# Constants in three parts, a first norm of half the batches, and the last inverse roots on VectorE

**Trace summary.** One profiled execution on the slowest core, in us unless ns is written; L12 is line 12 of the kernel. 1 busy time (PEld: TensorE's weight loads), 2 busy tenths in 40 slices (PEclk: granted clock), 3 DMA queues, 4 the chain that ended last, 5 costly groups with the idle time before them and its releaser, 6 DMA issues.

```text
span 2839.5 us, 53958 instructions
## 1 busy us (share of the span) xinstructions
PE 2283.3 (80%) x18477; PEld 1619.5 (57%) x18477; DVE 1997.0 (70%) x4497; ACT 1601.8 (56%) x4030; POOL 1260.9 (44%) x1143
## 2 busy tenths in 40 slices
PE   4999999999999999499888888888870466666673
PEld 3776766777777776377666666766660233333331
DVE  4677777767777776478888888888852366666664
ACT  2555555555555555166667666676651465566653
POOL 1001110001100110002777777777778577777777
PEclk9999999999999999598888887888775687888877
DMA  3322323223232232001211121111111233332221
GB/s 89 100 81 81 89 82 93 82 81 90 84 92 81 81 89 75 30 13 36 55 39 41 39 51 38 32 33 42 29 17 18 59 92 84 85 86 73 62 62 29
DMA packets 211237, 178.31 MB, mean 63 GB/s; under 512 B 104151, under 2 KB 189382, under 8 KB 211031
## 3 DMA queue, kind: packets, MB, share of 16 engines
q1 hardware_dynamic: 176151, 158.92, 20.4%
q0 software_dynamic: 34880, 16.62, 3.1%
HBM read 114.99 MB, written 73.50 MB: 66 GB/s over the span
## 4 chain that ended last, share of the span: by engine, by line
PE 39%; issue 22%; POOL 21%; DVE 9%; DMA 5%; ACT 3%; POOLq 1%; SPq 0%; DVEq 0%; ACTq 0%
PE PS L563 34%; POOL slots_scratch L1244 16%; POOL out L1274 4%; DMA out<-OE,IDX 4%; PE PS L633 2%; ACT S L982 1%; PE PS L612 1%; POOL rr L1258 1%; DVE QT L1764 1%; DVE QT L1761 1%; DVE QT L1763 1%; DVE OE L1765 1%; PE PS L617 1%; DVE QT L1754 1%; DVE QT L1758 1%
## 5 line engine op out<-in xcount | busy, mean ns | idle before, releaser
L1244 POOL DMA_INDIRECT slots_scratch<-ROW,SLOT x432 | 536.1, 1241 | 129.6 <-issue 129.6
L1274 POOL DMA_INDIRECT out<-OE,IDX x436 | 457.9, 1050 | 151.7 <-issue 117.4
L1334 DVE SCALAR_TENSOR_TENSOR TS<-S,PA 128x448 f32<-128x448 f32 x448 | 269.1, 621 | 126.8 <-ACT S L982 126.5
L982 ACT ACTIVATE S<-PS,b2c 128x448 f32<-128x448 f32 (+1 forms) x560 | 316.5, 628 | 66.3 <-PE PS L563 64.6
L563 PE MATMUL PS<-WQ,XNT 64*119 64x128 f32 x2592 | 297.4, 336 | 19.4
L982 ACT ACTIVATE RX<-R 126x64 f32<-126x64 f32 x436 | 156.3, 429 | 265.1 <-DMA WE<-experts_scratch 265.1
L1231 POOL COPY XB<-XNt 77x128 f32<-77x128 f32 x96 | 50.1, 522 | 575.7 <-PE PS L563 481.5
L563 PEld LDWEIGHTS PS<-WQ,XNT 64*119 64x119 f32 x2592 | 220.5, 214 | 106.6 <-PE PS L563 70.5
L563 PE MATMUL PS<-H,w2c 64*128 64x224 f32 x2240 | 279.5, 376 | 0.0
L1218 POOL TENSOR_TENSOR strs<-st,halfneg 77x8 f32<-77x8 f32 (+1 forms) x25 | 42.1, 1685 | 453.0 <-DVE st L1307 453.0
L563 PE MATMUL PS<-TS,w3c 128*64 128x224 f32 x2240 | 231.4, 353 | 0.0
(11 more groups left out here) (236 smaller groups left out, 5164.7 us busy)
## 6 DMA issues: line engine op xcount, KB each, us to landing
PA<-in_x_pad SPq DMA_DIRECT2D x224, 145.0 KB, 2.9
PB<-in_x_pad SPq DMA_DIRECT2D x224, 116.0 KB, 2.8
WE<-experts_scratch SPq DMA_DIRECT2D x109, 193.5 KB
slots_scratch<-zeros SPq DMA_DIRECT2D x96, 178.5 KB, 2.8
R<-slots_scratch SPq DMA_DIRECT2D x109, 133.9 KB
X<-h_scratch SPq DMA_DIRECT2D x16, 803.2 KB
out<-ROW SPq DMA_DIRECT2D x16, 803.2 KB
h_scratch<-OT SPq DMA_DIRECT2D x112, 112.0 KB, 1.9
```

The costliest lines, as they stand in the source:

```text
L982: return nc.scalar.activation(o, i, f, **kw)
L1244: gp.indirect_dma_start(out=slots_d[:, :], out_offset=bass.IndirectOffsetOnAxis(ap=SLOT[par][:, j:j + 1], axis=0), in_=ROW[par][:, j, :], ...
L1274: gp.indirect_dma_start(out=out_rows, out_offset=bass.IndirectOffsetOnAxis(ap=IDX[q][:, k4:k4 + 1], axis=0), in_=OE[q][:, k4, :], in_offse ...
L1334: ve.scalar_tensor_tensor(TS[0:m, c, :].rearrange("p (r w) -> p r w", w=HW), S[0:m, c, :].rearrange("p (r w) -> p r w", w=HW), 1.0, views( ...
```

**Old kernel.**

| what | value |
|---|---|
| time, median of 3 runs | 2845.67 us (2843.72 to 2846.6) |
| profiled execution: its own time, its span | 2841.59 us, 2839.5 us |
| busy share PE, DVE, ACT, POOL | 80%, 70%, 56%, 44% |
| chain that ended last, by engine | PE 39%, issue 22%, POOL 21%, DVE 9%, DMA 5%, ACT 3% |
| of it by line | PE L563 34%, POOL scatter into slots (L1244) 16%, POOL scatter into out (L1274) 4%, POOL rr (L1258) 1% |
| POOL scatters into slots, L1244 | 432, mean 1241 ns |
| POOL scatters into out, L1274 | 436, mean 1050 ns |

**Task.**

```python
x = input_weight * emb_table[tokens] + position_weight * table[pos_ids]      # text, 16 x 77 x 64
for l in range(6):
    xn = layernorm(x, ln1_w[l], ln1_b[l])         # the first of these is the "first norm"
    x = x + softmax(xn xn^T * scale + bias) xn    # 8 heads
    x = x + gelu(layernorm(x) @ w1[l] + b1[l]) @ w2[l] + b2[l]
h = concat([conv_gate(images), layernorm(x)])     # 16 x (3136 + 77) x 64
h = h + linear_attention(layernorm(h))            # ends in an rms norm: out / |out| * g * 8
xn = layernorm(h)                                 # its inverse root is rr3, that of the rms norm rr2
expert = argmax(xn @ gate_w + gate_b)
h = h + prob * relu(xn @ w1[expert] + b1) @ w2[expert] + b2     # 8 experts, with a capacity
```

**Patch.** The constants become three lists with a semaphore each: ten for the text, nine for the images (two ahead of the first tile's load, seven behind it), and the rest behind the second tile's load. Embedding and first norm are made for batches 0 to 7, and the norm for batches 8 to 15 inside the first tiles' steps, as later norms are. Scalings of the attention's constants move to the first stage's last tiles. In the second stage, for the last two batches, VectorE makes the inverse roots by an integer start and three Newton steps; for one of them (`b == NB`) ScalarE squares 18 of 27 chunks and VectorE nine. In the third stage SyncE reads the first four tiles' numbers and loads their weights ahead of the wait for the last scatters.

```diff
+        text_consts = [(posi[:], pos_ids), (vocab[:], vocab_d), (toki[:], x_txt), (tabs[:], table_d), (embs[:], emb), (iws[:, 0:1], iw),
+                       (iws[:, 1:2], pw), (lnw[:, 2, :], ln1w[0]), (lnw[:, 3, :], ln1b[0]), (ident[:], ident_d)]
+        image_consts = [(w1c[:], tw1), (b1c[:], tb1), (w2c[:], tw2), (b2c[:], tb2), (hmask[0:C, :], hmask_d[:, 0:HEADS // 2]),
+                        (hmask[C:P, :], hmask_d[:, HEADS // 2:HEADS]), (bias_t[:], bias_d), (w3c[:], tw3), (b3c[:], tb3)]
...
+        MOST_ACT = 18
+        def is_last(b):
+            return isinstance(b, int) and b >= NB
...
         def _(sp):
-            for dst, src in consts:
-                sp.dma_start(dst, src).then_inc(z["consts"], 16)
+            for dst, src in text_consts:
+                sp.dma_start(dst, src).then_inc(z["t_consts"], 16)
...
+            for dst, src in image_consts[0:2]:
+                sp.dma_start(dst, src).then_inc(z["i_consts"], 16)
             load_tile(0, 0, 0)
+            for dst, src in image_consts[2:]:
+                sp.dma_start(dst, src).then_inc(z["i_consts"], 16)
             load_tile(1, 1, 0)
+            for dst, src in consts:
+                sp.dma_start(dst, src).then_inc(z["consts"], 16)
...
+            firsts = [tile_number(q) for q in range(4)]
+            for q in range(4):
+                load_experts(firsts[q], q)
             for par in range(2):
                 sp.wait_ge(scat[par], 16 * CH * (NB // 2) + 16)
             for q in range(4):
-                load_r(q, q)
+                load_rows(firsts[q], q)
...
         # TensorE
-            pe.wait_ge(z["consts"], ALL_CONSTS)
+            pe.wait_ge(z["t_consts"], TEXT_CONSTS)
             pe.wait_ge(z["emb_oh"], 1)
...
+            embed(0)
+            embed(1)
+            pe.wait_ge(z["i_consts"], IMAGE_CONSTS)
...
         # ScalarE, second stage
                     if post1 and g == 6:
                         act.wait_ge(z["p_ms"], b)
-                        square_h2(1 - par, 0, 7)
+                        square_h2(1 - par, 0, 7 if b < NB else MOST_ACT)
...
         # GpSimd, second stage
             def batch(b, par, grp=True, pre=True, post1=True, post2=True):
-                if post1:
+                if post1 and not is_last(b):
                     pool.wait_ge(z["p_ss"], b)
                     gp.tensor_tensor(rr2[:, :], vv2[:, :], halfneg[0:CP, 0:CH], ALU.pow).then_inc(z["p_pow"], 1)
                 if post2:
                     pool.wait_ge(z["p_slot"], b - 1)
                     scatter(b - 2, par, range(0, MOST))
-                if post1:
+                if post1 and not is_last(b + 1):
                     pool.wait_ge(z["p_v3"], b)
                     gp.tensor_tensor(rr3[:, :], vv3[:, :], halfneg[0:CP, 0:CH], ALU.pow).then_inc(z["p_pw3"], 1)
...
         # VectorE, start
-            dve.wait_ge(z["consts"], ALL_CONSTS)
+            dve.wait_ge(z["t_consts"], TEXT_CONSTS)
...
+            one_hot(0)
+            one_hot(1)
             dve.wait_ge(z["emb_mm"], 1)
...
+            embedded(0)
+            ln_centre(0, 0, GB)
+            embedded(1)
+            dve.wait_ge(z["i_consts"], IMAGE_CONSTS)
+            ve.tensor_scalar(w3c[:, :, :], w3c[:, :, :], 0.5, None, ALU.mult)
+            ve.tensor_scalar(b2c[:, :], b2c[:, :], 0.5, None, ALU.mult).then_inc(z["dinit"], 1)
+            ln_variance(0, 0, GB)
+            ln_scale(0, 2, 0, GB)
...
         # VectorE, second stage
+            def inverse_root(o, v):
+                n = nt[:, 0:CH]
+                tail.after(ve.tensor_scalar(o.bitcast(I32), v.bitcast(I32), 1, None, ALU.logical_shift_right))
+                tail.after(ve.tensor_scalar(o.bitcast(I32), o.bitcast(I32), -1.0, MAGIC, ALU.mult, ALU.add))
+                for _ in range(3):
+                    tail.after(ve.tensor_tensor(n, o, o, ALU.mult))
+                    tail.after(ve.scalar_tensor_tensor(n, n, -0.5, v, op0=ALU.mult, op1=ALU.mult))
+                    tail.after(ve.scalar_tensor_tensor(o, n, 1.5, o, op0=ALU.add, op1=ALU.mult))
...
+                        if is_last(b):
+                            tail.after(o)
+                            inverse_root(rr3[:, :], vv3[:, :])
+                        else:
+                            o.then_inc(z["p_v3"], 1)
...
+                        if is_last(b):
+                            tail.after(o)
+                            inverse_root(rr2[:, :], vv2[:, :])
+                        else:
+                            o.then_inc(z["p_ss"], 1)
...
+                        if is_last(b):
+                            rest = SQ3[:, MOST_ACT:CH, :]
+                            shape = [CP, CH - MOST_ACT, C]
+                            tail.after(ve.tensor_tensor(rest, row1[:, MOST_ACT:CH, 0:C],
+                                                        bc(ms[:, MOST_ACT:CH].unsqueeze(2), shape), ALU.add))
+                            tail.after(ve.tensor_tensor(rest, rest, rest, ALU.mult))
+                            tail.after(ve.reduce_sum(vv3[:, MOST_ACT:CH], rest, AX))
```

More of the change, by code:

```diff
@@ L272, in early_fusion @@
         TILEI = sb("TILEI", [CP, 1], I32)
-        names = """consts zeroed dinit
+        names = """consts t_consts i_consts zeroed dinit
             pa_in0 pa_in1 conv_done relu_done gate_mm tanh_done prod_done mix_mm mix_out mt_done mt_tr st0 st1 h_text
@@ L282, in early_fusion @@
             p_lg p_d p_ex p_rt p_tri p_slot p_es p_t2 p1 p2 o_st s_sc0 s_sc1 crd
-            e_in0 e_in1 e_in2 e_in3 e_x e_xt e_xc e_h e_hm e_ym e_yc e_yb e_y e_o ed wpk u_count u_mm ud u_out u_st e_s0 e_s1 e_s2 e_s3""".split()
+            e_in0 e_in1 e_in2 e_in3 e_x e_xt e_xc e_h e_hm e_ym e_yc e_yb e_y e_o ed tl wpk u_count u_mm ud u_out u_st e_s0 e_s1 e_s2 e_s3""".split()
         z = {n: sem(n) for n in names}
@@ L299, in early_fusion @@
                   (gout_s[:, 0:C], gout), (gate_s[:], gate), (BD[:], bd_d), (TRI[:], tri_d), (KEEP[:], keep_d), (DESC[:], desc_d),
-                  (TKN[:], tokn_d), (PLACE[:], vocab_d[0:CP, :]), (lnw[:, 2, :], ln1w[0]), (lnw[:, 3, :], ln1b[0])]
+                  (TKN[:], tokn_d), (PLACE[:], vocab_d[0:CP, :])]
+        TEXT_CONSTS, IMAGE_CONSTS = 16 * len(text_consts), 16 * len(image_consts)
         ALL_CONSTS = 16 * len(consts)
@@ L463, in _ @@
                     if n == HALF_STEPS - 1:
-                        sp.wait_ge(z["ln_out"], 4 * l + 1)
+                        sp.wait_ge(z["ln_out"], 4 * l + 2)
                         for half in range(2):
@@ L489, in _ @@
                 store_tile(i, n % 2, n, GROUPS - 1)
-            sp.wait_ge(z["ln_out"], 4 * LAYERS + 1)
+            sp.wait_ge(z["ln_out"], 4 * LAYERS + 2)
             sp.dma_start(h_d.rearrange("(b n) c -> n b c", b=NB)[IMG:N, :, :], XNt[:, :, :]).then_inc(z["h_text"], 16)
@@ L521, in _, with tile_number, load_experts, load_rows @@
                 store_h(b, b % 2)
[L524 to L529, removed]
+            def tile_number(i):
+                return sp.value_load(used_d[bass.ds(i, 1), 0:1], min_val=0, max_val=E * TILES_E - 1)
+            def load_experts(tile, q):
+                sp.dma_start(WE[q][:, :], experts_d[tile // TILES_E]).then_inc(e_in[q], 16)
+            def load_rows(tile, q):
                 sp.dma_start(R[q][:, :, :].rearrange("p j c -> p (j c)"),
@@ L532, in load_r @@
                              ).then_inc(e_in[q], 16)
-                sp.dma_start(WE[q][:, :], experts_d[e]).then_inc(e_in[q], 16)
+            def load_r(i, q):
+                tile = tile_number(i)
+                sp.wait_ge(z["e_o"], i - 3)
+                load_rows(tile, q)
+                load_experts(tile, q)
             sp.wait_ge(z["wpk"], 80)
@@ L641, in text_values, with embed @@
                 last.then_inc(z["pv_done"], 1)
-            pe.wait_ge(z["consts"], ALL_CONSTS)
+            def embed(g):
+                pe.wait_ge(z["emb_oh"], g + 1)
+                for b in range(GB * g, GB * g + GB):
+                    last = mm(PS[0:SEQ, 1 + g, C * (b - GB * g):C * (b - GB * g) + C], tokf[:, SEQ * b:SEQ * b + SEQ], embs[:, :])
+                last.then_inc(z["emb_mm"], 1)
+            pe.wait_ge(z["t_consts"], TEXT_CONSTS)
             pe.wait_ge(z["emb_oh"], 1)
             for c in range(8):
[L647 to L651, removed]
+                mm(PS[0:SEQ, 3, 0:C], poh[:, c, :], tabs[:, c, :], start=(c == 0), stop=(c == 7))
+            embed(0)
+            embed(1)
+            pe.wait_ge(z["i_consts"], IMAGE_CONSTS)
             def ffn_turn(k, g):
-                wait_first(z["ln_out"], k * 2 + 2)
+                wait_first(z["ln_out"], k * 2 + 3)
                 for m in range(4):
@@ L729, in _ @@
             conv(0, 0, 1)
+            pe.wait_ge(z["embd"], 4)
             half_layers(pe, step)
+            pe.wait_ge(z["consts"], ALL_CONSTS)
             K = 2 * LAYERS - 1
@@ L1018, in chain_tanhs @@
                 gelu(k, 0)
-            act.wait_ge(z["consts"], ALL_CONSTS)
```

(110 more changed lines are left out.)

4 lines of the change are left out of this document (1 added, 3 removed).

**Outcome.** The edit saved 1.3% of the run time.

The changed kernel takes 2808.11 us (median of 4 runs, 2802.99 to 2816.1), the kernel before 2844.69 us (4 runs, 2843.6 to 2846.6). The ratio is 0.9873, with a 95% interval of 0.9849 to 0.9897: 36.6 us faster. The two profiled executions have spans of 2839.5 and 2806.5 us, 33.0 us apart, and what follows accounts for those 33.0 us.

The account below looks back on a forecast made before the run. Three changed stretches were each taken to sit on the path to the end: the start 19.5 us, the second stage 13 and the third 1.8, in sum 34 us. Likeliest time 2811 us, range 2803 to 2822.

Parts of the forecast that it names:

- The start: Up to the text's first norm: earlier constants, scalings off the path, half a norm; end at 28 us, gain 20 to 21.
- The charge of 1 us for work moved into tiles: Tiles where TensorE leads: the norm's second half and the attention constants come back there, charged at 1 us.
- The last batches: Second stage's end, GpSimd setting the pace: three powers go to VectorE, 14.0 us leave GpSimd, 13 counted.
- The third stage: First tile's start: rows requested about 1.1 us earlier with no weights behind them, 1.8 us reaching the end.
- The way to the other side: Last two batches' VectorE work delays slots and scatters, first tiles still wait for weights: about 2854 us; chance of slower 0.02.

**Why the prediction was right.**

The main cause, outright: the text's first norm ends 21.18 us earlier, and at the second stage's end GpSimd loses three powers from a queue that has no gaps, worth 15.21 us. Alone, the start's change took 2824.84 us and the second stage's change 2832.3 us, both against 2847.96 us: 23.1 and 15.7 us. The full change took 2808.11 us against 2844.69 us, 36.6 us. 2811 us were predicted.

**The start: right.** The forecast was that ten text constants would land 12.5 us before all 39, that scalings of 1.4 us would leave the path, and that half a norm would save another 7 us, 20 to 21 us in all, ending at 28 us. VectorE began 13.7 us earlier (6.89 in place of 20.59 us) and the norm ended at 27.71 us, 21.18 us earlier. With the loads split but the norm left whole it ended at 33.77 us, so the halved norm is worth 6.06 us and the loads with the scalings 15.12 us. The two terms missed in opposite directions, and their sum came out closer than either.

**The charge of 1 us for work moved into tiles: not seen.** From the norm's end to the second stage's first load the kernels took 1103.72 and 1103.75 us. Over seven profiles, with and without the change, that stretch took 1102.10 to 1107.03 us, so a cost below some 5 us would not be seen.

**The last batches: right, the size a little low.** The argument was that GpSimd's scatters set the pace there, that three powers of 4.67 to 4.69 us stood between them, and that VectorE's extra operations would cost about 1 us of the 14. The stretch fell from 136.69 to 121.48 us, 15.21 us, in the full change, and to the same 121.48 us with this part alone. The three powers, less the gaps that the scatters would have had in their place, are 13.9 us of it. Putting three idle powers back (the same operation on unused tiles), while VectorE kept the roots and the slots stayed early, brought 13.21 us back: GpSimd's time was the cause. VectorE's added small operations, for which the forecast took 1 us off, cost nothing that shows: the scatters beside the root chain took 1.08 us as elsewhere. The sum of the 81 scatters' own durations even fell, from 94.60 to 93.27 us, and that is the rest of the 15.21 us. Most of the fall lies in the scatters beside VectorE's three long operations: they took 2.34, 3.02 and 1.73 us before, and 2.30, 1.94 and 1.78 us after. In the kernel before the second of these operations waited 8.47 us for a power and so ran at another point of the queue; that this made the difference is likely but not tested.

The Trainium skill, in SBUF — State Buffer, section "Who interferes with whom", says that a VectorE instruction with two inputs in SBUF contends with a GpSimd instruction that reads SBUF, and that a reduction does not. The trace agrees: beside a 1.94 us TENSOR_REDUCE a scatter took 1.08 us, beside the long TENSOR_TENSOR operations that came 5 us later one took 2.30 us.

**The third stage: mechanism right, 1.8 us was a little much.** The forecast was that the first tile's rows would be asked for 1.1 us earlier, with no weights behind them to wait for, and that the 1.8 us would reach the end because GpSimd's scatters are nearly gapless from there on. With tile numbers and weights fetched ahead, the first tile's work began 2.18 us sooner after the last scatter, and GpSimd's scatters into out did follow each other without a gap above 0.5 us. But TensorE started at its lower clock, 1.2 GHz, and in the changed kernel's profile it stayed there until nearly 16 us after the last scatter's start, in place of 14 us; a group of eight matmuls took 2.05 us there that took 1.12 us in the kernel before. Seven profiles put the gain at the first scatter into out at 1.4 us on average (18.74 against 20.18 us), 0.95 us in the changed kernel's own profile.

**What the forecast did not contain:** 6.65 us lost in the first 360 us of the second stage, where neither kernel differs. The change is not the cause. A kernel that differs from the changed one only in three idle powers further on, and in filling their input tile at the start, came to that stretch within 0.03 us of the same time and took 356.70 us in it, not 362.98 us. With the start's change alone it took 356.14 us, with the loads split and the norm left whole 357.75 us, and without any change at the start 356.33, 355.80 and 360.30 us. Its length goes with TensorE's busy time, 292.4 us for 356.33 us and 305.4 us for 362.98 us, and so with the granted clock, 0.80 and 0.76. Why the clock differs between two executions of the same work stays open. The third stage's remainder, 594.09 against 596.33 us, gave 2.24 us back, in the scatters' own durations, and spread from 594.1 to 599.6 us over seven profiles. So 21.18, 15.21 and 0.95 us, less 4.3 us net in the other stretches, make the 33.0 us between the two spans; the medians of four runs each are 36.6 us apart. That the time came out within 3 us of the 2811 us is in part luck: these stretches alone move by some 5 to 7 us from one execution to the next, and the four runs of the changed kernel lie between 2802.99 and 2816.1 us.

**The way to the other side did not come about.** The forecast's rival, some 2854 us, needed VectorE's root chains to delay the slots that the scatters need, and the first tiles to wait as long as before for the convolution's weights. In the trace the slots were known 8 and 19 us before GpSimd came to them, and the first tile's convolution began at 16.44 us in place of 33.78 us.

**What to carry to other kernels.**

Give each consumer its own semaphore and put its loads first in the queue: with 39 loads issued some 0.46 us apart, waiting for all of them cost 13.7 us, and the first consumer needed ten. When one engine's queue has no gaps, count what stands in that queue: an operation that another engine can do while it waits anyway is worth its full duration, here three times 4.7 us, less the usual gap of 0.3 us between scatters. Before explaining a few microseconds in one trace, look at the same stretch in a profile in which nothing ahead of it was changed.

**What the runs showed of the hardware that was not expected.**

- The same instructions in the same order took 355.8 to 363.0 us in seven profiles of the second stage's first batches, with TensorE busy for 292 to 305 us at a mean granted clock of 0.80 to 0.76: the clock differs from one execution to the next, and the time with it.
- GpSimd's part of the last batches repeats to a few hundredths: 136.69 to 136.74 us in four profiles with the powers, 121.48 us twice without. In such a stretch one profile settles what medians with a spread of 6 us cannot.
- Scatters issued by GpSimd mostly took 1.08 us each, 0.30 us apart, and 1.7 to 3.0 us beside VectorE's long operations with two inputs of 1728 elements or more in SBUF.
